# The last norm and residual inside the last feed-forward, and a centred projection between the attentions

**Trace summary.** One profiled execution on the slowest core, in us unless ns is written; L12 is line 12 of the kernel. 1 busy time (PEld: TensorE's weight loads), 2 busy tenths in 40 slices (PEclk: granted clock), 3 DMA queues, 4 the chain that ended last, 5 costly groups with the idle time before them and its releaser, 6 DMA issues. The chain is left out here.

```text
span 2715.4 us, 29865 instructions; the slowest of 8 cores (2698.8 to 2715.4 us)
## 1 busy us (share of the span) xinstructions
PE 2186.6 (81%) x9921; PEld 861.0 (32%) x10120; DVE 1003.7 (37%) x1367; ACT 1122.0 (41%) x1260; POOL 164.3 (6%) x167
## 2 busy tenths in 40 slices
PE   4899999999856337887899899987886999999820
PEld 1322222222222113332344344433332444444300
DVE  2223332323214656654423222146555223221155
ACT  3577879888922214554222022025564121111120
POOL 2000000000002430000000000000000000000000
PEclk9999999999978759998999999998998999999965
DMA  8000000000051150000244644320000443444315
GB/s 116 8 9 9 1 9 9 9 1 1 1 155 62 45 110 1 1 1 16 48 77 70 105 70 78 68 68 1 1 1 16 78 74 65 74 72 75 54 48 199
DMA packets 46785, 129.43 MB, mean 48 GB/s; under 512 B 11168, under 2 KB 15520, under 8 KB 44720
## 3 DMA queue, kind: packets, MB, share of 16 engines
q0 software_dynamic: 28656, 89.47, 20.1%
q1 hardware_dynamic: 17984, 38.04, 4.0%
HBM read 200.11 MB, written 16.78 MB: 80 GB/s over the span
## 5 line engine op out<-in xcount | busy, mean ns | idle before, releaser
L753 ACT ACTIVATE PTbuf<-psD,negb 128x1024 bf16<-128x1024 f32 x512 | 547.9, 1117 | 95.8 <-PE psD L636 94.9
L1567 PE MATMUL psF<-xhat,w1b 128*128 128x512 bf16 x1378 | 333.6, 382 | 30.2 <-DMA w1b<-w1t 13.8
L1587 PE MATMUL psF<-Gbuf,w2b 128*128 128x512 bf16 x1379 | 312.2, 387 | 18.4 <-DMA w2b<-w2t 16.9
L1571 PE MATMUL psF<-xhat,w1b 128*128 128x512 bf16 x1320 | 315.3, 379 | 1.3
L1695 DVE SCALAR_TENSOR_TENSOR Gbuf<-psF,s_b1i,gel 128x512 bf16<-128x512 f32 (+1 forms) x176 | 132.1, 751 | 478.0 <-ACT gel L1634 462.2
L1634 ACT ACTIVATE gel<-psF,s_b1i 128x512 bf16<-128x512 f32 x168 | 115.4, 687 | 466.5 <-PE psF L1571 466.5
L652 PE MATMUL psD<-PTbuf,vTM 128*128 128x512 bf16 x982 | 293.6, 388 | 5.0 <-issue 3.8
L636 PE MATMUL psD<-x_res 64*128 64x512 bf16 x1024 | 201.8, 388 | 25.5 <-ACT PTbuf L753 16.8
L1567 PEld LDWEIGHTS psF<-xhat,w1b 128*128 128x128 bf16 x1408 | 137.4, 98 | 201.1 <-issue 43.0
L1587 PEld LDWEIGHTS psF<-Gbuf,w2b 128*128 128x128 bf16 x1408 | 139.5, 99 | 190.8 <-issue 30.9
L1571 PEld LDWEIGHTS psF<-xhat,w1b 128*128 128x128 bf16 x1344 | 131.4, 98 | 158.8 <-issue 0.3
(11 more groups left out here) (234 smaller groups left out, 2212.4 us busy)
## 6 DMA issues: line engine op xcount, KB each, us to landing
w1b<-w1t POOLq DMA_DIRECT2D x84, 512.0 KB, 5.1
w2b<-w2t POOLq DMA_DIRECT2D x32, 704.0 KB, 6.8
x_res<-xq SPq DMA_DIRECT2D x4, 2048.0 KB, 27.0
xsave<-x_res SPq DMA_DIRECT2D x4, 2048.0 KB, 7.5
xo<-xsave SPq DMA_DIRECT2D x4, 2048.0 KB, 12.1
yT<-tmpo SPq DMA_DIRECT2D x4, 2048.0 KB, 7.7
wkvA<-wkvh POOLq DMA_DIRECT2D x6, 1024.0 KB, 21.6
x_res<-xq POOLq DMA_DIRECT2D x4, 1024.0 KB, 30.2
```

Of the source, the lines that this page charges most:

```text
L753: sc.activation(pt[:, sl:sl + 2, :], pb[:, 2 * (gi % 2):2 * (gi % 2) + 2, :], AF.Exp, bias=negb[:, gi // 16:gi // 16 + 1], scale=0.125).th ...
L1567: mm = pe.matmul(pb[:, sg, :], w1b[:, jp, ci, 0:128], xh[:, ci, o:o + QB], start=(ci == 0), stop=(ci == 7))
L1571: mm = pe.matmul(pb[:, 2 + sg, :], w1b[:, jp, ci, 128:256], xh[:, ci, o:o + QB], start=(ci == 0), stop=(ci == 7))
L1587: mm = pe.matmul(pb[:, bank, :], w2b[:, fp, j, :], G[:, j, o:o + QB], start=(j == 0), stop=(j == NJ - 1))
```

**Timings so far.**

| | us |
|---|---|
| median of 3 runs (2715.82 to 2734.58) | 2731.86 |
| profiled execution, slowest core | 2716.91 |
| its span from first to last instruction | 2715.4 |
| `dense_post_phase`: first instruction | 768.83 |
| local attention after it: first instruction | 979.55 |
| last add of the last feed-forward starts | 2567.10 |
| busy in the span: TensorE / ScalarE / VectorE / GpSimd | 2186.6 / 1122.0 / 1003.7 / 164.3 |
| mean granted TensorE clock of that core | 0.911 |

**Computes.**

```python
def _layernorm(x, axis=-1, eps=1e-5):
    m = jnp.mean(x, axis=axis, keepdims=True)
    v = jnp.var(x, axis=axis, keepdims=True)
    return (x - m) / jnp.sqrt(v + eps)

def _L0_attn_ref(x, qkv_w, qkv_b, proj_w, proj_b):
    ...
    out = jnp.einsum('bsd,ed->bse', out, proj_w) + proj_b
    return out

def _layer(x, ...): 
    ...
    x = x + o @ wo
    ...
    h = h @ w1 + b1
    a, g = jnp.split(h, 2, axis=-1)
    h = a * jax.nn.gelu(g, approximate=False)
    x = x + h @ w2 + b2
    return x

x = x + _layernorm(_L0_attn_ref(_layernorm(x), ...))
x = x + _layernorm(_L0_ffn_ref(_layernorm(x), ...))
```

**Modification.** The projection weights are loaded to the place of x as float32 during the last pair of heads, and VectorE subtracts from each row its mean over the output channels while it rounds them to bfloat16, so that the projected values have mean zero in every token; the bias is centred likewise. x minus its own mean (kept from the first norm) is used in place of x, so the sums of values fall away in `dense_post_phase` and only sums of squares stay, chunk by chunk. GpSimd no longer computes there; it issues the loads of the local attention's weights, which the local attention issued before. The mean is kept in DRAM (`mx`) and comes back in the last norm. In the last feed-forward, blocks 0 and 1 are normalised, added and stored in pieces between the gated products of the second half; blocks 2 and 3 are summed chunk by chunk beside the w2 products and finished behind them. `out_phase` is gone. Tiles of all phases are cut from one area by hand (`carve`), and the weights of the second local attention are issued at gated products 6, 10 and 14 of the second half instead of ahead of it.

```diff
+            if blk == 28:
+                sp.wait_ge(S("qk_mm").h, S("qk_mm").at((7, 7)))
+                sp.dma_start(out=b.wPf, in_=b.projP[:, :, :]).then_inc(S("ld_wp").h, S("ld_wp").tick("wp", 16))
...
+    def centre_vector(ve, c):
+        if c == 0:
+            ve.wait_ge(S("ld_wp").h, S("ld_wp").at("wp"))
+            ve.wait_ge(S("av_mm").h, S("av_mm").at(12 * 16 - 1))
+        ve.reduce_sum(b.wsum[:, c:c + 1], b.wPf[:, c, :], axis=AX.X).then_inc(S("wp_c").h, S("wp_c").tick((c, 0)))
+        ve.wait_ge(S("wp_c").h, S("wp_c").at((c, 0)))
+        ve.tensor_scalar(b.wsum[:, c:c + 1], b.wsum[:, c:c + 1], -1.0 / 1024, None, ALU.mult).then_inc(
+            S("wp_c").h, S("wp_c").tick((c, 1)))
+        ve.wait_ge(S("wp_c").h, S("wp_c").at((c, 1)))
+        ve.tensor_scalar(wP[:, c, :], b.wPf[:, c, :], b.wsum[:, c:c + 1], None, ALU.add).then_inc(
+            S("wp_c").h, S("wp_c").tick((c, 2)))
...
+            if p == 7 and s >= 31 and s % 4 == 3:
+                if s < 63:
+                    centre_vector(ve, s // 4 - 7)
...
-        gp.dma_start(out=wP[:], in_=b.projP[:, :, :]).then_inc(S("ld_wp").h, S("ld_wp").tick("wp", 16))
-        for i in range(5):
-            if i < 4:
-                gp.wait_ge(S("att_nrm").h, S("att_nrm").at(i))
-                gp.wait_ge(S("ld_x%d" % i).h, S("ld_x%d" % i).at(i))
...
+        gp.wait_ge(S("ld_x2").h, S("ld_x2").at(2))
+        extra(gp, 0)
+        extra(gp, 1)
+        extra(gp, 2)
 
     def sync(sp):
-        for qb in range(NQB):
-            w = S("ld_x%d" % qb)
-            sp.dma_start(out=xr(qb, 0, 8), in_=b.xq[qb]).then_inc(w.h, w.tick(qb, 16))
-        for qb in range(NQB):
-            sp.wait_ge(S("x_att").h, S("x_att").at(("v", qb)))
-            sp.wait_ge(S("x_attp").h, S("x_attp").at(("p", qb)))
-            sp.dma_start(out=b.xsave[qb], in_=xr(qb, 0, 8)).then_inc(S("st_xs%d" % qb).h, S("st_xs%d" % qb).tick(qb, 16))
+        for q in range(NQB):
+            w = S("ld_x%d" % q)
+            if q:
+                sp.wait_ge(S("ld_x%d" % (q - 1)).h, S("ld_x%d" % (q - 1)).at(q - 1))
+            sp.dma_start(out=xr(q, 0, 8), in_=b.xq[q]).then_inc(w.h, w.tick(q, 16))
+        sp.dma_start(out=b.mx, in_=b.stm[:]).then_inc(S("st_mx").h, S("st_mx").tick("mx", 16))
+        for q in range(NQB):
+            s0, s1 = S("st_xs%d" % q), S("st_xt%d" % q)
+            sp.wait_ge(S("x_att").h, S("x_att").at((q, 0)))
+            sp.dma_start(out=b.xsave[q, :, 0:4, :], in_=xr(q, 0, 4)).then_inc(s0.h, s0.tick(q, 16))
+            sp.wait_ge(S("x_att").h, S("x_att").at((q, 1)))
+            sp.dma_start(out=b.xsave[q, :, 4:8, :], in_=xr(q, 4, 8)).then_inc(s1.h, s1.tick(q, 16))
+        sp.wait_ge(S("st_mx").h, S("st_mx").at("mx"))
...
+    def att_tensor(pe, q):
+        if q >= 2:
+            pe.wait_ge(S("lnvar").h, S("lnvar").at(("A", q - 2)))
+        for c in range(8):
+            pe.wait_ge(S("sq_a").h, S("sq_a").at(8 * q + c))
+            mm = pe.matmul(pb[:, 4 + q % 2, :], b.c_on[:], psqA[:, c, :], start=(c == 0), stop=(c == 7))
+        mm.then_inc(S("sumsq").h, S("sumsq").tick(("A", q)))
+
+    def h2_tensor(pe, q):
+        if q >= 2:
+            pe.wait_ge(S("lnvar").h, S("lnvar").at(("H", q - 2)))
+        elif q == 0:
             pe.wait_ge(S("bpe").h, S("bpe").at("all"))
-        sums_tensor(pe, S, b, ("H", qb), pb[:, 6, :], pb[:, 7, :], lambda c: cast2[:, qb % 2, c, :],
-                    lambda c: psq[:, 2, c, :])
+        for c in range(8):
+            pe.wait_ge(S("sq").h, S("sq").at(("H", q, c // 4)))
+            mm = pe.matmul(pb[:, 6 + q % 2, :], b.c_on[:], psqH[:, c, :], start=(c == 0), stop=(c == 7))
+        mm.then_inc(S("sumsq").h, S("sumsq").tick(("H", q)))
...
+            for f in range(8):
+                proj_tensor(pe, q, f)
+                if f == 0 and q:
+                    att_tensor(pe, q - 1)
+                if f == 2 and q >= 2:
+                    h2_tensor(pe, q - 2)
+        att_tensor(pe, 3)
         h2_tensor(pe, 2)
-        att_tensor(pe, 3)
         h2_tensor(pe, 3)
...
+    def ln_scalar(sc, k, ps, lnv, rstd):
+        sc.wait_ge(S("sumsq").h, S("sumsq").at(k))
+        sc.activation(lnv, ps, AF.Ln, bias=b.s_cf[:, 0:1], scale=1.0 / 1024).then_inc(
+            S("lnvar").h, S("lnvar").tick(k))
+        sc.wait_ge(S("lnvar").h, S("lnvar").at(k))
+        sc.activation(rstd, lnv, AF.Exp, scale=-0.5).then_inc(S("rstd").h, S("rstd").tick(k))
+
+    def att_ln(sc, q):
+        if q:
+            sc.wait_ge(S("att_nrm").h, S("att_nrm").at((q - 1, 1)))
+        ln_scalar(sc, ("A", q), pb[:, 4 + q % 2, :], b.sqm[:], b.st2r[:])
+
+    def h2_ln(sc, q):
+        ln_scalar(sc, ("H", q), pb[:, 6 + q % 2, :], b.sqm2[:], b.str_[:, q * QB:(q + 1) * QB])
+
+    def h2_square(sc, q, h):
+        if q and h == 0:
+            sc.wait_ge(S("sumsq").h, S("sumsq").at(("H", q - 1)))
+        sc.wait_ge(S("x_att").h, S("x_att").at((q, h)))
+        sc.activation(psqH[:, 4 * h:4 * h + 4, :], xr(q, 4 * h, 4 * h + 4), AF.Square).then_inc(
+            S("sq").h, S("sq").tick(("H", q, h)))
...
+        for q in range(NQB):
+            for f in range(8):
+                n = q * 8 + f
+                sc.wait_ge(S("p_mm").h, S("p_mm").at(n))
+                if f == 0 and q >= 2:
+                    sc.wait_ge(S("x_att").h, S("x_att").at((q - 2, 1)))
+                sc.activation(attb[:, q % 2, f, :], pb[:, n % 4, :], AF.Identity, bias=b.s_bpe[:, f:f + 1]).then_inc(
+                    S("att_ev").h, S("att_ev").tick(n))
+                if f == 1 and q:
+                    att_ln(sc, q - 1)
+                if f == 3 and q >= 2:
+                    h2_ln(sc, q - 2)
+                if f in (5, 7) and q:
+                    h2_square(sc, q - 1, (f - 5) // 2)
+        att_ln(sc, 3)
+        h2_ln(sc, 2)
+        h2_square(sc, 3, 0)
+        h2_square(sc, 3, 1)
+        h2_ln(sc, 3)
...
+    def sub_vector(ve, q):
+        ve.wait_ge(S("ld_x%d" % q).h, S("ld_x%d" % q).at(q))
+        ve.tensor_tensor(xr(q, 0, 8), xr(q, 0, 8), mean_x(q, 8), ALU.subtract).then_inc(
+            S("x_sub").h, S("x_sub").tick(q))
+
+    def att_vector(ve, q, h):
+        at = attb[:, q % 2, 4 * h:4 * h + 4, :]
+        ve.wait_ge(S("rstd").h, S("rstd").at(("A", q)))
+        ve.tensor_tensor(at, at, bc(b.st2r[:], 4), ALU.mult).then_inc(S("att_nrm").h, S("att_nrm").tick((q, h)))
+        ve.wait_ge(S("att_nrm").h, S("att_nrm").at((q, h)))
+        ve.wait_ge(S("x_sub").h, S("x_sub").at(q))
+        ve.tensor_tensor(xr(q, 4 * h, 4 * h + 4), xr(q, 4 * h, 4 * h + 4), at, ALU.add).then_inc(
+            S("x_att").h, S("x_att").tick((q, h)))
+
+    def scale_vector(ve, q):
+        ve.wait_ge(S("rstd").h, S("rstd").at(("H", q)))
+        ve.wait_ge(S("st_xs%d" % q).h, S("st_xs%d" % q).at(q))
+        ve.tensor_tensor(xr(q, 0, 4), xr(q, 0, 4), rstd_x(q, 4), ALU.mult).then_inc(S("x_new").h, S("x_new").tick((q, 0)))
+        ve.wait_ge(S("st_xt%d" % q).h, S("st_xt%d" % q).at(q))
+        ve.tensor_tensor(xr(q, 4, 8), xr(q, 4, 8), rstd_x(q, 4), ALU.mult).then_inc(
+            S("x_new").h, S("x_new").tick((q, 1)))
...
+        for q in range(NQB):
+            for f in range(8):
+                n = q * 8 + f
+                ve.wait_ge(S("att_ev").h, S("att_ev").at(n))
+                if f == 0 and q:
+                    ve.wait_ge(S("sumsq").h, S("sumsq").at(("A", q - 1)))
+                ve.tensor_tensor(psqA[:, f, :], attb[:, q % 2, f, :], attb[:, q % 2, f, :], ALU.mult).then_inc(
+                    S("sq_a").h, S("sq_a").tick(n))
+                if f == 0:
+                    sub_vector(ve, q)
+                if f in (2, 3) and q:
+                    att_vector(ve, q - 1, f - 2)
+                if f == 5 and q >= 2:
+                    scale_vector(ve, q - 2)
+        att_vector(ve, 3, 0)
+        att_vector(ve, 3, 1)
+        scale_vector(ve, 2)
+        scale_vector(ve, 3)
 
...
-        if extra is not None:
-            extra(gp)
...
+                if hf and extra is not None and j in (6, 10, 14):
+                    extra(gp, (j - 6) // 4)
...
+    def osums_tensor(pe, q, c):
+        k = ("O", q)
+        bank = osum_bank(q)
+        if c == 0 and q == 1:
+            pe.wait_ge(S("var").h, S("var").at(("O", 0)))
+        if q >= 2:
+            pe.wait_ge(S("cast").h, S("cast").at(("O", q, c)))
+            pe.wait_ge(S("sq").h, S("sq").at(("O", q, c)))
+        elif c % 2 == 0:
+            pe.wait_ge(S("cast").h, S("cast").at(("O", q, c // 2)))
+            pe.wait_ge(S("sq").h, S("sq").at(("O", q, c // 2)))
+        sqv = sq4[q - 2][:, c % 4, :] if q >= 2 else psq(c)
+        pe.matmul(pb[:, bank, :], b.c_on[:], ocast(q, c, c + 1)[:, 0, :], start=(c == 0), stop=(c == 7)).then_inc(
+            S("sumx").h, S("sumx").tick(k))
+        pe.matmul(pb[:, bank + 1, :], b.c_on[:], sqv, start=(c == 0), stop=(c == 7)).then_inc(
+            S("sumsq").h, S("sumsq").tick(k))
+        S("sumsq").after[("O", q, c)] = S("sumsq").n
...
```

(117 more changed lines are left out.)

**Outcome.** The kernel now needs 7.7% less time.

| | before | after |
|---|---|---|
| undisturbed executions, us | 2715.4 to 2734.58 | 2512.73 and 2515.13 |
| ratio, 95% interval | | 0.9227 [0.9155, 0.93] |
| span of the profiled execution, slowest core | 2715.4 | 2510.9 |
| mean granted TensorE clock of that core | 0.911 | 0.939 |

A forecast was written before the change was run, and what follows sets the result against it. Nothing keeps TensorE full where the change acts; afterwards VectorE, not TensorE, sets the projections between the attentions. Savings of 107 + 18 + 89 = 214 us off 2731.86 give 2518 us, range 2490 to 2556.

The forecast's parts named there:

- the weights of the projection are already there, which saves 20 us: Start of the stage between the attentions: TensorE no longer waits for projection weights, so about 20 us go.
- the stage between the attentions takes 103 us, 107 less: Stage between dense and local attention: about 103 us instead of 210, 107 saved.
- VectorE, at 75 us, as what sets the time from first to last projection: Stage between the attentions: VectorE's 75 us plus a wait for x, not TensorE's 66, set about 80 us.
- The tail was forecast at 22 us: End of the stage between the attentions: the last block's normalisation, store and scaling add some 22 us.
- The forecast's own reason: Stage between the attentions: without sums of values 256 + 40 matmuls stay, 66 us; VectorE has about 19 us per block.
- the local attention's weights are already loaded, which saves 18 us: Local attention: TensorE idled up to 35.3 us for weights, 15 to 20 us after the stage; 18 saved.
- a tail of 44 us: After the last product: sums, roots, two blocks of passes, a mean and a store take 44 us instead of 147.
- the last feed-forward takes 64 matmuls of sums more, 14 us: Last feed-forward: the 64 matmuls of sums now lie in it and cost 14 us.
- The way to the other side that the forecast named: Last feed-forward, second half: ScalarE table loads and VectorE pieces stall TensorE, its clock falls; 2740 us; slower by over 1%: 0.01.
- The sum, 214 us: Whole kernel: 107 (stage between the attentions) + 18 (local attention) + 89 (end) = 214 us off 2731.86.

**Why the prediction was right.**

The kernel got 7.7% faster; its executions took 2512.7 and 2515.1 us, where 2518 was forecast with a range of 2490 to 2556. **The main cause is that serial work left two stretches in which TensorE stood idle for half of the time or more: the stage between the attentions went from 208.4 to 107.1 us, and the time behind the last product, the tail of the kernel, from 148.5 to 45.4 us. Part of the work of that tail now lies in the last feed-forward, which grew by 26.5 us.** Within the first, the largest part is the centred projection: with the sums of values, the means and their passes put back, that stage alone took 169.0 us, 61.9 more. Within the second, it is the placement: with the norm of the first two blocks of 512 tokens put behind the feed-forward again the tail took 104.3 us, 58.9 more, while the feed-forward got 17.8 us shorter, 2555.6 us in all.

1. *The forecast: the weights of the projection are already there, which saves 20 us.* The wait is gone (22.4 us before on core 3, none after). Put back, with the centring left out, TensorE waited 22.6 us again, but the stage grew by only 13.1. So the term was too large: the weights' wait stands in for others of TensorE, of which 8.0 us were gone in that run on core 3 (3.5 for the bias, 4.5 for VectorE). The centring itself, 17 us of VectorE work in the dense attention (8 times 1.21 + 0.15 + 0.75), moved the end of that phase by nothing that can be seen (772.6 and 772.9 us with and without it). The phase did end 2.5 us later than before the change (770.1), also where the centring was left out; what causes that is open.

2. *The forecast: the stage between the attentions takes 103 us, 107 less.* It took 107.1 us, 101.3 less. The forecast named VectorE, at 75 us, as what sets the time from first to last projection, about 80 us. VectorE was busy for 58.40 + 16.27 = 74.7 us, but over the whole stage with its tail; in the 84.8 us of the projections TensorE was busy for 70.38 and VectorE for 58.40. That step failed: VectorE was not what limited this part. What lay between was mostly one wait of 11.9 us, behind a store of x that VectorE waited for. With the weights of the local attention loaded later that store wait was gone, and the projections took 75.3 us with TensorE busy for 70.57 and VectorE for 58.46. The tail was forecast at 22 us and is 20.1.

3. *What made that stage short.* Each part was taken back by itself. The sums of values and the passes with the means put back: +61.9 us. Sums and squares by block instead of by chunk: +16.3. Three chunks of eight of the add and the scaling on GpSimd: +11.7. The projection weights loaded late: +13.1. Together 103.0; the loads of the local attention's weights in this stage take 10.8 back, which leaves 92 of the 101.3 us. The parts need not add up, and the missing 9 us were not split further; no run put back GpSimd's third pass per block of before, the subtraction of the mean. The forecast's own reason (fewer matmuls, fewer passes) is the 61.9.

4. *The forecast: the local attention's weights are already loaded, which saves 18 us.* That phase got 21.9 us shorter, and 24.1 longer with the loads put back. But 10.8 us of it are paid in the stage before: the loads run beside the stores of x, whose median time to landing is 9.9 us with them and 4.8 without (core 3), and VectorE may not scale a block before its store has landed. It waited between 8.3 and 11.2 us for that on the four cores, and not at all with the loads issued later. The net gain is 13.3 us, a price the forecast did not have.

5. *The forecast: a tail of 44 us.* It is 45.4 us: sums and roots until 2474.1 us, then two blocks of twelve passes of 1.23 us, with a mean in between. This term was right to 2 us. From the timeline of VectorE on core 3 (start, us):

```profile
2465.53 0.75 DVE L1761 SCALAR_TENSOR_TENSOR x_res<-psF,s_b,x_res 128x512 f32<-128x512 f32 x1 [3.90 <-PE psF L1588]
...
2474.11 1.23 DVE L1788 TENSOR_TENSOR x_res<-x_res,arena 128x1024 f32<-128x1024 f32 x1
2475.44 1.23 DVE L1793 TENSOR_TENSOR x_res<-x_res,stat_r 128x1024 f32<-128x1024 f32 x1
2476.84 1.23 DVE L1800 TENSOR_TENSOR x_res<-x_res,arena 128x1024 f32<-128x1024 f32 x1 [0.17 <-DVE x_res L1793]
...
2489.38 0.68 DVE L1782 TENSOR_TENSOR sqm<-arena,sqm 128x512 f32<-128x512 bf16 x1
...
2505.09 1.23 DVE L1800 TENSOR_TENSOR x_res<-x_res,arena 128x1024 f32<-128x1024 f32 x1
```

6. *The forecast: the last feed-forward takes 64 matmuls of sums more, 14 us.* It got 26.5 us longer. This is the term that was mis-sized most. The matmuls cost what was said: 32 of them run back to back, 16 from 2245.21 to 2248.66 us, 0.216 us each. Most of the rest is waiting for weights, 18.0 us instead of 8.1 on core 3. What the norm reads and writes (xsave in, y out) is now moved while weights of the products are fetched, and the slowest load of w2 took 14.7 us to land, against 8.0 before the change. With the norm of the first two blocks behind the feed-forward it took 8.9, TensorE waited 8.3 us less for weights in the second half, and the feed-forward was 17.8 us shorter, where 32 matmuls make 7. That points at the transfers, but the same run also moves VectorE's and ScalarE's pieces. I did not try to move those transfers alone, so which of them crowds the weights is open.

7. *The way to the other side that the forecast named*, stalls by table loads on ScalarE, did not come. The squares between two gelus loaded no table; only the roots did, two loads of 1.28 us for each of the two blocks. TensorE's waits for a gated product were 0.6 us in the whole phase on core 3 and 2.6 on core 5, and its granted clock was 0.99 in the second half. The Trainium skill, "ScalarE: Activation LUTs", section "What ACT_TABLE_LOAD costs", measures about 1283 ns for the load and a drain of about 1380 ns with it. The load agrees with the 1.28 us of this trace; behind it the next instruction started within 0.03 us, and ahead of it the one before had ended 0.01 us earlier, so this trace shows no drain of that size at these loads. The section "Table sets: the hidden batching unit" of the same page of the Trainium skill has cheap functions, such as relu and copy, in every set; the squares' lack of a load would follow if the square is one of them, which no run here shows by itself.

8. *Not forecast:* the first feed-forward and the second local attention together got 7.5 us shorter. There the weights of the second local attention are now issued at three points of the second half instead of at once ahead of it. TensorE's longest wait for a load of w1 there fell from 11.1 us to 2.2 at most, the total from between 9.3 and 11.8 us to between 1.6 and 8.0 on the four cores. No run put that issue back, so it is the likely cause and not a shown one.

The sum, 214 us, was 9 us above the 204.6 of the traces, and that these lie so close is partly luck: the last feed-forward cost 12.5 us more than forecast and the stage between the attentions saved 5.7 less, and against that stood the 7.5 us that were not forecast and 3.9 more of the first local attention. The sum was taken off the median of 2731.86, which lies 15 us above the profiled execution of 2716.91; this second error has the other sign, and so 2518 came out within 6 us of the 2512.7 and 2515.1 measured.

TensorE's waits in the stage between the attentions (core 3; engine, tile and line, what it waited for, us in total, times, longest), before:

```profile
PE psP L395 <- DVE sqm L382: 39.5, 2, 21.5
PE psP L863 <- DMA wP<-projP: 22.4, 1, 22.4
PE psP L873 <- ACT attb L913: 21.4, 2, 13.1
PE psP L399 <- ACT psq L921: 9.0, 4, 2.8
```

and after, where `arena` is the one area that all tiles are cut from:

```profile
PE psD L861 <- DVE arena L974: 14.7, 2, 11.9
PE psD L871 <- ACT arena L906: 6.5, 2, 4.8
PE psD L841 <- DVE bv L961: 3.5, 1, 3.5
```

The largest of before, 39.5 us for the moments of a block (L382), has no counterpart: there are no moments left (mean and variance, worked out on VectorE), only a sum of squares that ScalarE reads from PSUM. Of the 14.7 us after, 11.9 are one wait for squares of VectorE, which was itself held for 9.2 us then by the store of x.

**What to carry to other kernels.**

Where a norm follows a projection, centre the weights and the bias once: the sums of values, the moments and the passes with the mean all go, and in the stage here, where the norm of one block runs beside the projection of the next, this was worth 62 us of 169. A norm at the end of a kernel belongs between the products of the phase before it, as far as its blocks are final there (41 us net for two blocks of four), but count the transfers that move along with it, not only the matmuls. A load issued early is not free either: ask which store or weight load it runs beside, and who waits for that one.

**What the runs showed of the hardware.**

- Three loads of 1 MB (as bfloat16) beside the stores of x doubled the stores' time to landing, 4.8 to 9.9 us in the median, and held VectorE for 9.2 us (core 3). The Trainium skill, "DMA: Bandwidth & Descriptors", section "Rules for kernel authors", has transfers issued by different engines run on the same 16 DMA engines and interleave. The two kernels agree with it: the loads are issued by GpSimd and the stores by SyncE, and the stores still slow down.
- Beside GpSimd's passes VectorE's own operations took longer: with three of eight chunks of the add and the scaling on GpSimd, VectorE's squares of 128 x 512 (bfloat16) took 0.88 us in the mean instead of 0.42 and its scaling of 128 x 2,048 (float32) 3.02 instead of 2.29. VectorE was busy for 82.2 us instead of 74.7 though it had less to do, and the stage was 11.7 us longer.
- Squares on ScalarE between two gelus loaded no table; the logarithm behind a gelu did, and so did the next gelu, 1.28 us each.
